# Fewer, larger register loads, packed bank numbers and eight PSUM banks in a graph kernel, with half of a layer's products moved to an earlier loop

## The chip, the cores and the metric

The kernel runs on one core of a Trainium2 chip. The metric is the device time of one execution in microseconds (us), the median of several runs. TensorE is called PE here, VectorE DVE, ScalarE ACT, GpSimd POOL and SyncE SP. Each engine has a sequencer, which works through its own list of instructions: it loads registers, computes addresses, waits for semaphores and hands the work on to the engine.

## The reference, cut to what matters

The reference is a stack of four graph layers over 6250 nodes of 48 features and 206250 directed edges. What the change touches is the first layer, a Chebyshev filter of order 16, and the preparation for it:

```python
tx_prev = node_emb
out = tx_prev @ weights[0]
tx = lhat(node_emb)              # lhat: weighted sum over the neighbours
out = out + tx @ weights[1]
for k in range(2, K):            # K = 16
    tx_new = 2.0 * lhat(tx) - tx_prev
    out = out + tx_new @ weights[k]
    tx_prev, tx = (tx, tx_new)
return jax.nn.relu(out + bias)
```

The kernel evaluates this sum in another order, in which each feature matrix product is taken of the input: it first needs all 16 products x @ weights[k], a table called xw.

## The kernel before, in words

Nodes stand in 49 blocks of 128 (NB = 49, P = 128), edges in tiles of 128. The stages run one after another, each ended by a barrier of all engines.

**Sort** (`sort_edges`, from L180). SP loads the keys, fills the table sorted1 in HBM with blanks (53 transfers, L262), then clears sorted2 (L264) and loads x (L266). DVE marks each edge's blocks, 16 tiles per instruction (`marks16`, L461 by its helper), into a ring of U = 4 buffers, and PE counts block pairs with 16 small matmuls per instruction of DVE (`histogram`, L360). There are 101 such steps (NH). When they are done, DVE copies the counts (L482), and the main loop over 404 groups of 4 tiles begins; there POOL writes each record to its place by indirect DMAs (L301), once SP's fills have landed.

**Pairs** (`pair_tables`, from L596). DVE computes a table of (tile, destination block) pairs. PE has the matmuls that this needs (L691, L696, L709, L714), and between them, as filler, all products of x with W: for each of 49 blocks a transpose of x (L674) and two matmuls of 384 columns (`x_times_w`, L684); ACT copies the transposed block (L723) and the two results (L733), and every 7 blocks issues a DMA to xw (L737). SP loads W in 16 small DMAs (L845) and, once the table is ready, writes it out and loads it back into the tile `tabs` (L850 to L859). POOL gathers node embeddings (L665).

**Build** (`build_counts`, from L885). The counts matrix is built in PSUM. It works on 568 chunks (NCH) of 4 pairs. For each pair DVE makes two one-hot tiles: at_src (128 x 128, L1058) and at_dst (128 x 512, L1059), in a ring of HOTS = 4 chunks. PE multiplies them into a PSUM bank of 512 columns (L955). For a finished bank ACT copies it out (L989), sets it to zero (L978) and counts up s_free; POOL casts it to 8 bits (L1032); ACT issues DMAs of the rows (L999) and, every four rows, of the 8-bit strips (L969). Which tile a pair reads and which bank it goes to are numbers in `tabs`: DVE's sequencer loads 8 of them per two chunks (L1054), PE's 10 (8 bank offsets and two values of s_free to wait for), ACT's 13 per row. The loads are made by the helper `values` (its TENSOR_LOAD instructions carry L878), from 16-bit elements. A row of the matrix has JB = 13 column groups; group b uses bank b % 8 in every row, so that PE can be 5 groups ahead of ACT's clearing. DVE waits with s_pair for PE to have finished the chunk four before; PE waits with s_hot for DVE's chunk and with s_free for ACT's.

After it come the layers. The edge loops of layers 1 and 2 also use `values`, to load 4 numbers of 32 bits each from `block_of`.

Of the kernel before, what the change touches and what calls it, by code (L numbers as in the profile page):

```python
# [15 lines left out]
P = 128  # L16
N = 6250
D = 48
# [32 lines left out]
NH = T // H16  # L51
assert NH * H16 == T and NH % 4 == 1 and NT <= TW

# [52 lines left out]
def gnn_kernel(nc, h, out):  # L106
# [14 lines left out]
    with ctx:  # L121
# [24 lines left out]
        with ExitStack() as c1:  # L146
            tab = lambda name, w: sb(name, [NB, w], F32, c1)
            cnt, start1, ends = tab("cnt", NB), tab("start1", NB), tab("ends", 2)
            lower = sb("lower", [P, P], F32, c1)
            ones = sb("ones", [P, P], F32, c1)  # L150
            sort_edges(nc, h, sb, (r_row, weight, lane, place2), (cnt, start1, ends, lower, ones), x_sb, eye,
                       sorted1, sorted2, passed)
            tabs = sb("tabs", [P, PE_ROW * KB * P // LOADS], I16, c1)
            doff = sb("doff", [P, NCH * CHUNK], F32, c1)
            pair_tables(nc, h, sb, (cnt, start1, ends, lower, ones), block_of, eye, tabs, doff, dram, x_sb, xw, (z_table, u_table, e_parts), passed)
            build_counts(nc, sb, tabs, doff, sorted1, counts, strips8, outdeg, many, edges2, passed)
# [22 lines left out]
def sort_edges(nc, h, sb, edges, tables, x_sb, eye, sorted1, sorted2, passed):  # L179
# [8 lines left out]
    with stage(nc, "sort") as (sem, c1):  # L188
# [5 lines left out]
        relation = sb("relation_s", [P, T], I32, c1)  # L194
        half_pi = sb("half_pi_s", [P, 1], F32, c1)
# [30 lines left out]
        rank = c1.enter_context(nc.psum_tensor("rank", [P, 512], F32))  # L226

# [23 lines left out]
        with nc.Block() as block:  # L251
            @block.sync
            def _(sp):
# [3 lines left out]
                sp.dma_start(relation[:, :], h["relation"]).then_inc(s_edge, 16)  # L257
                sp.wait_ge(s_fill, 2)
# [7 lines left out]
                sp.dma_start(x_sb[:, :, :], h["x"]).then_inc(s_xin, 16)  # L266
# [43 lines left out]
            def _(act):  # L310
# [30 lines left out]

                copies(0, 0)
# [6 lines left out]
                loop(act, body)  # L349

            @block.tensor
            def _(pe):
# [68 lines left out]

                turn(0, 0, 0)
# [169 lines left out]
PE_ROW = 16  # L592
# [3 lines left out]
def pair_tables(nc, h, sb, tables, block_of, eye, tabs, doff, dram, x_sb, xw, node_tables, passed):  # L596
# [12 lines left out]
    with stage(nc, "pairs") as (sem, c1):  # L609
# [18 lines left out]
        turned = sb("turned_tab_p", [P, P], I16, c1)  # L628
        pe_rows = sb("pe_rows_p", [P, P // LOADS, PE_ROW], I16, c1)
        turned_f = sb("turned_off_p", [P, P], F32, c1)  # L630
        ps = c1.enter_context(nc.psum_tensor("pair_ps", [P, 2048], F32))
        CB, HK = 7, K // 2
# [10 lines left out]
        w_y = sb("w_y", [D, K, D], F32, c1)  # L643
# [4 lines left out]
        s_wy, s_turn_y, s_xT_y, s_y_mm, s_y_out = sem("s_wy"), sem("s_turn_y"), sem("s_xT_y"), sem("s_y_mm"), sem("s_y_out")  # L648
# [3 lines left out]
        with nc.Block() as block:  # L652
# [17 lines left out]
            def _(pe):  # L670
                def turn(b):
                    if b > 1:
                        pe.wait_ge(s_xT_y, b - 1)
                    nc.tensor.transpose(turned_y[b % 2][0:D, 0:P], x_sb[:, b, :], eye[:, :]).then_inc(s_turn_y, 1)  # L674

                def x_times_w(lo, hi):
                    for b in range(lo, hi):
                        if b + 1 < NB:
                            turn(b + 1)
# [18 lines left out]
                pe.wait_ge(s_wy, 16 * K)  # L698
                turn(0)
                x_times_w(0, 4)  # L700
                pe.wait_ge(s_tab, 2)
                ended_before(0)
                x_times_w(4, 8)
                pe.wait_ge(s_tab, 3)
                ended_before(1)
                x_times_w(8, 14)
# [5 lines left out]
                x_times_w(14, 28)  # L712
                pe.wait_ge(s_tab, 5)
                nc.tensor.transpose(ps[:, 0:P], packed[:, :, :].rearrange("p n b -> p (n b)"), eye[:, :]).then_inc(s_mat, 1)  # L714
                x_times_w(28, NB)

            @block.scalar
            def _(act):
# [6 lines left out]
                for b in range(NB):  # L725
                    if b + 1 < NB:
# [8 lines left out]
                    if b % CB == CB - 1:  # L735
                        act.wait_ge(s_y_out, 2 * (b + 1))
                        act.dma_start(xw.rearrange("k p b o -> p k (b o)")[:, :, c * CB * D:(c + 1) * CB * D],  # L737
                                      y_rows[:, v, :, :]).then_inc(s_y_kept[v], 16)
                act.wait_ge(s_y_kept[0], 16 * 4)
                act.wait_ge(s_y_kept[1], 16 * 3)  # L740

            @block.vector
            def _(dve):
# [21 lines left out]
                for n in range(2):  # L765
# [40 lines left out]
                step(v.tensor_scalar(jm[:, :], jj[:, :], float(JB - 1), None, ALU.min))  # L806
                step(v.tensor_copy(j_i[:, :], jm[:, :]))
                step(v.tensor_scalar(j_i[:, :], j_i[:, :], 7, 9, ALU.bitwise_and, ALU.logical_shift_left))
                step(v.tensor_copy(packed[:, 1, :], j_i[:, :]))
                step(v.tensor_scalar(jm[:, :], jm[:, :], 1.0, None, ALU.add))  # L810
                step(v.scalar_tensor_tensor(packed[:, 2, :], got[:, :, 2 * JB:LOAD].rearrange("p b o -> p (b o)"), float(JB),
                                            jm[:, :], ALU.mult, ALU.add))
# [3 lines left out]
                step(v.memset(pe_rows[0:KB, :, :], 0))  # L816
                of = lambda n: ps[n * KB:(n + 1) * KB, 0:P].rearrange("b (c u) -> b c u", u=LOADS)
                step(v.tensor_copy(pe_rows[0:KB, :, 0:LOADS], of(1)))
                for n in range(LOADS // CHUNK):
                    last_of = (n + 1) * CHUNK  # L820
                    step(v.tensor_copy(pe_rows[0:KB, :, LOADS + n:LOADS + n + 1], of(2)[:, :, last_of - 1:last_of]))
# [15 lines left out]
            def _(sp):  # L837
# [5 lines left out]
                for j in range(K):  # L843
                    k = K - 1 - j
                    sp.dma_start(w_y[:, j, :], h["w0"][k % 2 * D:(k % 2 + 1) * D, k // 2, :]).then_inc(s_wy, 16)  # L845
# [10 lines left out]
                sp.dma_start(tabs[0:1, :], t_pe.rearrange("c w -> (c w)").unsqueeze(0)).then_inc(s_loaded, 16)  # L856
# [26 lines left out]
def build_counts(nc, sb, tabs, doff, sorted1, counts, strips8, outdeg, many, edges2, passed):  # L883
# [8 lines left out]
    with stage(nc, "build") as (sem, c2):  # L892
# [35 lines left out]
        with nc.Block() as block:  # L928
# [12 lines left out]
            def _(pe):  # L941
# [16 lines left out]
                pe.wait_ge(s_free, NB * JB + 5)  # L958
# [4 lines left out]
            def _(act):  # L963
                act.sem_inc(s_free, 5)
# [7 lines left out]
                def bank(b):  # L972
                    return acc[:, (b % 8) * BANK:(b % 8) * BANK + width(b)]

                def clear(n, b):

                    act.wait_ge(s_evac, n)
                    nc.scalar.activation(bank(b), none[:, 0:width(b)], ACT.Copy).then_inc(s_free, 1)  # L978

                def body(i, s, half, r, sends):  # L980
                    at = values(nc, mybir.EngineType.Activation, tabs[64:65, bass.ds(s * H16, JB)], NCH + HOTS)
                    for b in range(JB):
# [6 lines left out]
                        nc.scalar.activation(wide[:, b * BANK:b * BANK + w], bank(b), ACT.Copy,  # L989
                                             accum_out=part[:, bass.ds(s, 1), b:b + 1].rearrange("p o b -> p (o b)")  # L990
                                             ).then_inc(s_evac, 1)
                        if b > 0:
                            clear(s * JB + b, b - 1)
                        elif not isinstance(s, int) or s > 0:
                            clear(s * JB, JB - 1)
# [13 lines left out]
                clear(NB * JB, JB - 1)  # L1009
# [28 lines left out]
            def _(dve):  # L1038
# [11 lines left out]
                def chunks(i):  # L1050
                    for v in range(HOTS):
                        c = i * HOTS + v
                        if v % 2 == 0:
                            tile = values(nc, mybir.EngineType.DVE, tabs[32:33, bass.ds(c * CHUNK, LOADS)], NT - 1)  # L1054
                        wait_alone(dve, s_pair, c + 1, passed_dve)
                        for u in range(CHUNK):
                            of = ends[:, bass.ds(tile[v % 2 * CHUNK + u], 1), :].rearrange("p o f -> p (o f)")
# [1293 lines left out]
```

## Time and profile before

| | us |
|---|---|
| median of 3 runs (11351.14 to 11358.33) | 11357.57 |
| the profiled execution, its own time | 11346.73 |
| its span | 11345.0 |
| PE / DVE / POOL / ACT busy in the span | 8428.8 / 5652.9 / 6858.0 / 2450.2 |

The profile is of one execution. Busy times are of the engines themselves; register loads, branches and semaphore waits of a sequencer are not counted as busy. "Idle before" is the engine's idle time ahead of an instruction, with what ended it; "issue" means that the profile shows nothing that it waited for. The stretches that the change touches are the histogram (about 22 to 197 us), the pairs stage (about 2358 to 2562) and the build stage (about 2562 to 4206).

### The profile page before, as it was taken

Reading aid. Unit: us, or ns where it says so; the run is one execution under the profiler, and the core shown is the slowest. Engines: PE = TensorE matmul, PEld = TensorE weight load, DVE = VectorE, ACT = ScalarE, POOL = GpSimd, SP = SyncE. Lnnn points to the kernel's source line nnn. Section 1 sums busy time; section 2 is a strip of 40 time slices with the busy share of each in tenths; the row PEclk is TensorE's granted clock in tenths of the full one; section 3 lists DMA queues with packets and bytes.
Section 4 is the critical chain, followed back from the end, with each engine's and each line's share of the span. In section 5 each row is a group of like instructions: output and inputs, shape, how many; then the busy total and the mean of one; then the engine's idle time right before and its main releaser. Section 6 shows DMA issues by size and latency. Waiting matters only on the chain. (4 is left out here: it accounts for less than half of the span.)

```text
span 11345.0 us, 242830 instructions
## 1 busy us (share of the span) xinstructions
PE 8428.8 (74%) x66830; PEld 6975.0 (61%) x66831; DVE 5652.9 (50%) x21485; ACT 2450.2 (22%) x7438; POOL 6858.0 (60%) x7282
## 2 busy tenths in 40 slices
PE   5888888885555559999999979999997633333336
PEld 4666666641111129999999978889886433333336
DVE  8444444427788872222222266666665244444433
ACT  1333333324444430000000022222222000000000
POOL 2777777742222227767677467777774377777770
PEclk9999999996666669999999955555555555555557
DMA  4111111134444338888888822222222111111124
GB/s 168 32 32 32 32 32 32 32 81 143 155 157 152 128 135 275 267 265 266 266 267 263 263 46 51 51 51 50 51 51 36 37 21 21 21 21 21 21 20 144
DMA packets 845608, 1188.51 MB, mean 105 GB/s; under 512 B 454989, under 2 KB 670942, under 8 KB 838318
## 3 DMA queue, kind: packets, MB, share of 16 engines
q1 hardware_dynamic: 295888, 785.90, 22.1%
q0 software_dynamic: 211744, 150.26, 7.4%
q10 hardware_dynamic: 337728, 249.09, 7.3%
q8 instruction: 150, 2.46, 0.1%
q14 instruction: 98, 0.80, 0.0%
HBM read 877.76 MB, written 306.90 MB: 104 GB/s over the span
## 5 line engine op out<-in xcount | busy, mean ns | idle before, releaser
L1231 PE MATMUL acc<-parts,cbuf 128*128 128x144 bf16 x36015 | 2266.8, 227 | 52.1 <-DVEq L1311 28.2
L1231 PEld LDWEIGHTS acc<-parts,cbuf 128*128 128x128 fp8e4 x36015 | 2265.7, 98 | 53.1 <-issue 53.1
L301 POOL DMA_INDIRECT sorted<-record_s,row_s x1616 | 1638.1, 1014 | 704.6 <-issue 701.9
L2267 POOL DMA_INDIRECT sorted<-record2c,row2c x1616 | 1568.9, 971 | 661.3 <-issue 513.8
L1415 POOL DMA_INDIRECT got<-r_table,ring x1668 | 1585.6, 951 | 511.9 <-issue 473.3
L1415 POOL DMA_INDIRECT got<-u_table,ring x1668 | 1582.6, 949 | 515.1 <-issue 390.9
L1791 PE MATMUL sum<-got,onehot 128*128 128x48 f32 x3336 | 800.8, 415 | 1313.9 <-issue 953.2
L1791 PEld LDWEIGHTS sum<-got,onehot 128*128 128x128 f32 x3336 | 742.8, 328 | 1372.0 <-issue 993.5
L955 PE MATMUL acc_b<-at_dst,at_src 128*128 128x512 bf16 x2272 | 894.9, 555 | 743.2 <-DVE at_dst L1059 319.5
L1032 POOL CAST narrow_b<-wide_b 128x512 fp8e4<-128x512 f32 (+1 forms) x637 | 417.6, 658 | 1225.1 <-ACT wide_b L989 1222.6
L955 PEld LDWEIGHTS acc_b<-at_dst,at_src 128*128 128x128 bf16 x2272 | 280.6, 123 | 1357.5 <-issue 1327.1
L1059 DVE TENSOR_SCALAR at_dst<-lanes_b,doff,ends_b 128x512 bf16<-128x512 f16 x2272 | 977.3, 430 | 0.0
L1348 DVE TENSOR_REDUCE y<-acc 128x192 f32<-128x576 f32 x210 | 133.6, 678 | 1622.6 <-PE acc L1231 1622.6
L1058 DVE TENSOR_SCALAR at_src<-lanes_b,ends_b 128x128 bf16<-128x128 f16 x2272 | 692.6, 305 | 306.8 <-issue 227.0
L408 PE MATMUL found<-nxt_s,hotT_s 49*128 49x98 f32 x3232 | 816.4, 431 | 0.0
L1824 DVE TENSOR_TENSOR agg<-agg,sum 128x48 f32 x1668 | 339.8, 204 | 909.3 <-PE sum L1791 730.4
L1587 PEld LDWEIGHTS sum_p<-msg,onehot 128*128 128x128 f32 x3336 | 732.8, 322 | 4.5 <-DVE msg L1683 1.8
L408 PEld LDWEIGHTS found<-nxt_s,hotT_s 49*128 49x128 f32 x3232 | 717.2, 324 | 5.9
L1587 PE MATMUL sum_p<-msg,onehot 128*128 128x49 f32 x3336 | 717.8, 387 | 0.4
L520 DVE TENSOR_TENSOR prod_s<-found,hot_s 128x392 f32<-128x392 f32 x404 | 229.0, 567 | 710.8 <-PE found L408 710.8
L989 ACT ACTIVATE wide_b<-acc_b 128x512 f32<-128x512 f32 (+1 forms) x637 | 363.3, 570 | 949.5 <-PE acc_b L955 643.2
L382 PE MATMUL turned_s<-eye_b_s,hot_s 128*98 128x128 bf16 x1620 | 268.6, 320 | 393.8 <-DVE hot_s L461 393.8
(317 smaller groups left out, 12746.1 us busy)
## 6 DMA issues: line engine op xcount, KB each, us to landing
cbuf<-strips SPq DMA_DIRECT2D x784, 784.0 KB
counts<-wide_b ACTq DMA_DIRECT2D x98, 768.0 KB, 3.2
counts<-wide_b ACTq DMA_DIRECT2D x49, 1024.0 KB
strips<-narrow_b ACTq DMA_DIRECT2D x12, 3136.0 KB, 13.1
sorted<-fill_s SPq DMA_DIRECT2D x53, 688.0 KB
rec_b<-sorted SPq DMA_DIRECT2D x106, 344.0 KB
rec<-sorted SPq DMA_DIRECT2D x421, 86.0 KB
record_s<-in_attr ACTq DMA_DIRECT2D x404, 80.0 KB, 2.4
```

Source lines behind the costliest of these rows:

```text
L301: pool.indirect_dma_start(out=sorted1, out_offset=bass.IndirectOffsetOnAxis(ap=row[:, u, j:j + 1].bitcast(U32), axis=0), in_=record[:, u, ...
L408: mm = nc.tensor.matmul(found[v][:, j * BK:(j + 1) * BK], hotT32[:, v, j * P:(j + 1) * P], nxt[:, u, j, :], start=True, stop=True)
L955: mm = nc.tensor.matmul(acc[:, bass.ds(at[v % 2 * CHUNK + u], BANK)], at_src[:, v, u, :], at_dst[:, v, u, :], start=False, stop=True, skip ...
L989: nc.scalar.activation(wide[:, b * BANK:b * BANK + w], bank(b), ACT.Copy, accum_out=part[:, bass.ds(s, 1), b:b + 1].rearrange("p o b -> p ...
L1032: nc.gpsimd.tensor_copy(narrow[:, half, 4 * b:4 * b + n, r * P:(r + 1) * P], wide[:, b * BANK:b * BANK + n * P].rearrange("p (j c) -> p j ...
L1058: nc.vector.tensor_scalar(at_src[:, v, u, :], lanes[:, 0:P], of[:, 1:2], None, ALU.is_equal)
L1059: mark = nc.vector.tensor_scalar(at_dst[:, v, u, :], lanes[:, :], doff[:, bass.ds(c * CHUNK + u, 1)], of[:, 0:1], ALU.add, ALU.is_equal)
L1231: mm = nc.tensor.matmul(of_strip(p, u, 0, W3), cbuf[:, u, s * P:(s + 1) * P], parts[:, slot, s, :], start=(s == 0), stop=(s == NB - 1))
L1415: pool.indirect_dma_start(out=got[:, slot, j, :], out_offset=None, in_=table, in_offset=bass.IndirectOffsetOnAxis(ap=ring[:, ring_slot, j: ...
L1587: mm = nc.tensor.matmul(sum_p[:, j * MW:(j + 1) * MW], onehot[:, u, j, :], msg[:, u % 2, j, :], start=True, stop=True)
L1791: mm = nc.tensor.matmul(sum_p[u % 2][:, j * D:(j + 1) * D], onehot[:, u, j, :], got[:, u, j, :], start=True, stop=True)
L2267: pool.indirect_dma_start(out=self.out, out_offset=bass.IndirectOffsetOnAxis(ap=self.row[:, b, t:t + 1].bitcast(U32), axis=0), in_=self.re ...
```

## The change

Three things. First, in the build stage the tables are loaded into registers once per four chunks, 16 pairs, in place of once per two: DVE's sequencer loads 16 registers in one TENSOR_LOAD (8 before), and PE's loads 8 (10 before). For that, the bank numbers of 4 pairs are packed, 3 bits each, into one 16-bit word, and PE's sequencer takes each out with a shift and a mask. Second, groups go round all eight banks over row ends: group b of row s is in bank (13 s + b) % 8, and the lead of PE over ACT's clearing is 8 groups, not 5. Third, of the 49 blocks of x times W, the first 24 (BX) are computed in the histogram's loop, one block in each iteration of four steps, by PE and ACT; the transposes there use PSUM of `grown`, the products that of `alike`. SP's loads of x and W move to the front of the sort stage, ahead of the fills, and W stays in SBUF until the pairs stage, where 25 blocks are left, sent in DMAs of 5 blocks. DVE has three more small instructions for packing in the pairs stage, and PE's points at which the table's matmuls come in are moved to (2, 4, 7, 13) blocks of the 25.

```diff
+BX = 24
+YB = 4
@@ sort_edges, sync
+                sp.dma_start(x_sb[:, :, :], h["x"]).then_inc(s_xin, 16)
+                for j in range(K):
+                    k = K - 1 - j
+                    sp.dma_start(w_y[:, j, :], h["w0"][k % 2 * D:(k % 2 + 1) * D, k // 2, :]).then_inc(s_wy, 16)
                 sp.wait_ge(s_fill, 2)
...
-                sp.dma_start(x_sb[:, :, :], h["x"]).then_inc(s_xin, 16)
@@ sort_edges, scalar
+                def keep_product(b, n, v, at):
+                    wait_alone(act, s_y_mm, 2 * b + n + 1, passed_act)
+                    nc.scalar.activation(y_rows[:, v, n * HK:(n + 1) * HK, bass.ds(at * D, D)],
+                                         y_ps[n][:, 0:HK * D].rearrange("p (k o) -> p k o", o=D), ACT.Copy).then_inc(s_y_out, 1)
+                act.wait_ge(s_xin, 16)
+                for c in range(BX // YB):
+                    v = c % 2
+                    if c > 1:
+                        act.wait_ge(s_y_kept[v], 16 * (c // 2))
+                    with act.Fori(0, YB) as i:
+                        b = i + c * YB
+                        nc.scalar.activation(x_c[:, :], x_sb[:, bass.ds(b, 1), :].rearrange("p b f -> p (b f)"), ACT.Copy
+                                             ).then_inc(s_xc, 1)
+                        wait_alone(act, s_turn_x, b + 1, passed_act)
+                        nc.scalar.activation(xT_s[:, :], turned_x[0:D, 0:P], ACT.Copy).then_inc(s_xT, 1)
+                        for n in range(2):
+                            keep_product(b, n, v, i)
+                    act.wait_ge(s_y_out, 2 * YB * (c + 1) + 2)
+                    act.dma_start(xw.rearrange("k p b o -> p k (b o)")[:, :, c * YB * D:(c + 1) * YB * D],
+                                  y_rows[:, v, :, :]).then_inc(s_y_kept[v], 16)
@@ sort_edges, tensor
-                with pe.Fori(0, NH // U - 1) as i:
-                    for v in range(U):
+                with pe.Fori(0, BX) as i:
+                    histogram(i * U + 1, 1, False, False)
+                    wait_alone(pe, s_xc, i + 1, passed_pe)
+                    nc.tensor.transpose(turned_x[0:D, 0:P], x_c[:, :], eye[:, :]
+                                        ).then_inc(s_turn_x, 1)
+                    for v in range(1, U):
                         histogram(i * U + v + 1, (v + 1) % U, False, False)
+                        if v > 1:
+                            x_times_w(i, v - 2)
@@ build_counts, tensor
-                        if v % 2 == 0:
+                        if v == 0:
                             at = values(nc, mybir.EngineType.PE,
-                                        tabs[0:1, bass.ds(i * (HOTS // 2 * PE_ROW) + v // 2 * PE_ROW, LOADS + 2)], 7 * BANK)
-                        wait_alone(pe, s_free, at[LOADS + v % 2], passed_pe)
+                                        tabs[0:1, bass.ds(i * (HOTS // 2 * PE_ROW), HOTS // 2 * PE_ROW)], 8 ** CHUNK - 1)
+                        word = at[v // 2 * PE_ROW + v % 2]
+                        wait_alone(pe, s_free, at[v // 2 * PE_ROW + LOADS // CHUNK + v % 2], passed_pe)
                         wait_alone(pe, s_hot, c + 1, passed_pe)
                         for u in range(CHUNK):
-                            mm = nc.tensor.matmul(acc[:, bass.ds(at[v % 2 * CHUNK + u], BANK)], at_src[:, v, u, :],
+                            bank = ((word << (9 - 3 * u)) if u < 3 else word) & (7 * BANK)
+                            mm = nc.tensor.matmul(acc[:, bass.ds(bank, BANK)], at_src[:, v, u, :],
                                                   at_dst[:, v, u, :], start=False, stop=True, skip_group_check=True)
@@ build_counts, scalar
-                act.sem_inc(s_free, 5)
+                act.sem_inc(s_free, 8)
...
-                def bank(b):
-                    return acc[:, (b % 8) * BANK:(b % 8) * BANK + width(b)]
+                def bank(row, b):
+                    at = (row * JB + b) % 8 * BANK
+                    return acc[:, at:at + width(b)]
@@ build_counts, vector
-                        if v % 2 == 0:
-                            tile = values(nc, mybir.EngineType.DVE, tabs[32:33, bass.ds(c * CHUNK, LOADS)], NT - 1)
+                        if v == 0:
+                            tile = values(nc, mybir.EngineType.DVE, tabs[32:33, bass.ds(c * CHUNK, HOTS * CHUNK)], NT - 1)
```

## Rows read from the trace of the kernel before

**Rows 1.** Busy time by stretch: span, then us busy (instructions) per engine, granted clock, DMA share, GB/s.
```profile
25.00:195.00 170.00, 88.97 (x1591) 76.38 (x1588) 169.97 (x103) 0.00 (x0) 0.00 (x0) 1.00 0.52 213
2358.00:2562.00 204.00, 182.45 (x330) 79.91 (x330) 32.04 (x64) 56.68 (x147) 55.08 (x53) 1.00 0.45 114
2572.00:4203.00 1631.00, 893.01 (x2269) 280.14 (x2270) 1326.31 (x4647) 703.63 (x1907) 417.33 (x636) 0.66 0.40 142
```

**Rows 2.** Groups of DVE in the build stretch: count, busy us, mean ns, idle before.
```profile
L1059 DVE TENSOR_SCALAR at_dst<-lanes_b,doff,ends_b 128x512 bf16<-128x512 f16 x2272 | 977.3, 430 | 0.0
L1058 DVE TENSOR_SCALAR at_src<-lanes_b,ends_b 128x128 bf16<-128x128 f16 x2272 | 692.6, 305 | 306.8 <-issue 227.0 <-PE acc_b L955 78.7
```

**Rows 3.** Waits of PE in the build stretch: us in total, times, longest.
```profile
PE acc_b L955 <- DVE at_dst L1059: 319.5, 190, 7.5
PE acc_b L955 <- ACT acc_b L978: 231.7, 104, 12.6
```

**Rows 4.** Instructions on `tabs`: count, ns min/median/max, first and last start.
```profile
L878 PEldq TENSOR_LOAD <-tabs x284: 2382/2402/9798, 2563.4 to 4198.4; - x142
L878 DVEq TENSOR_LOAD <-tabs x284: 1823/1954/8354, 2569.5 to 4196.3; - x142
L878 ACTq TENSOR_LOAD <-tabs x49: 2971/3654/10502, 2563.2 to 4144.3; - x49
```

**Rows 5.** The same of `block_of`, four registers each, in layers 1 and 2.
```profile
L878 DVEq TENSOR_LOAD <-block_of x834: 339/343/401, 6591.0 to 11067.1; - x167
```

**Rows 6.** Timeline of DVE in the build stage: start, us, instruction, idle before it.
```profile
3103.32 0.26 DVE L1058 TENSOR_SCALAR at_src<-lanes_b,ends_b 128x128 bf16<-128x128 f16 x1 [0.33 <-issue]
...
4198.51 0.26 DVE L1058 TENSOR_SCALAR at_src<-lanes_b,ends_b 128x128 bf16<-128x128 f16 x1 [0.93 <-PE acc_b L955]
```

**Rows 7.** Timeline of the pairs stage: two transposes of PE one block apart, and the first.
```profile
2449.52 0.41 PE L674 MATMUL turned_y<-eye,x_sb 128*48 128x128 f32 x1
2452.72 0.41 PE L674 MATMUL turned_y<-eye,x_sb 128*48 128x128 f32 x1
...
2369.75 0.62 PE L674 MATMUL turned_y<-eye,x_sb 128*48 128x128 f32 x2 [3.57 <-DMA w_y<-in_w]
```

**Rows 8.** The end of the pairs stage, and the landing time of its transfers.
```profile
2551.98 0.38 ACTq L737 DMA_DIRECT2D xw<-y_rows  x1
2562.02 0.56 POOL L1018 IOTA lanes_b<- 128x512 f16 x1 [125.82 <-POOLq L96]
...
DMA to landing us min/median/max: 9.0/9.7/21.1
```

**Rows 9.** SP and POOL in the pairs stage: the table's first store, its last, the gathers.
```profile
2486.93 0.32 SPq L850 DMA_DIRECT2D t_off<-turned_off_p  x1
2503.60 0.40 SPq L862 DMA_DIRECT2D u_table<-u_rest  x1
...
L665 POOL DMA_INDIRECT of_node<-z_table,kind x49: 940/944/4184, 2370.3 to 2435.3; - x49
```

**Rows 10.** Timeline of the histogram: one step, the last step and what follows.
```profile
189.47 0.90 PE L360 MATMUL found<-hot_s 128*49 128x49 bf16 x16 [0.80 <-DVE hot_s L461]
191.17 0.89 PE L360 MATMUL found<-hot_s 128*49 128x49 bf16 x16 [0.81 <-DVE hot_s L461]
...
196.72 0.20 DVE L482 COPY cnt<-found 49x49 f32<-49x49 f32 x1 [0.16 <-DVE cutoff_s L478]
```

**Rows 11.** A copy of ACT in the pairs stage.
```profile
2445.16 0.49 ACT L733 ACTIVATE y_rows<-y_ps 128x384 f32<-128x384 f32 x1 [1.27 <-PE y_ps L684]
```

**Rows 12.** DMA issues of SP: the first fill, x, W; and POOL's first put.
```profile
3.36 84.84 SPq L262 DMA_DIRECT2D sorted<-fill_s  x53
92.40 1.52 SPq L266 DMA_DIRECT2D x_sb<-in_x  x1
...
2361.15 7.41 SPq L845 DMA_DIRECT2D w_y<-in_w  x16
...
212.99 1.14 POOL L301 DMA_INDIRECT sorted<-record_s,row_s  x1 [203.81 <-issue]
```

More of the change, by code:

```diff
@@ L51 @@
 NH = T // H16
+BX = 24
+YB = 4
+assert NH == 4 * (BX + 1) + 1 and BX % (2 * YB) == 0 and (NB - BX) % 5 == 0
 assert NH * H16 == T and NH % 4 == 1 and NT <= TW
@@ L150, in gnn_kernel @@
             ones = sb("ones", [P, P], F32, c1)
-            sort_edges(nc, h, sb, (r_row, weight, lane, place2), (cnt, start1, ends, lower, ones), x_sb, eye,
+            w_y = sb("w_y", [D, K, D], F32, c1)
+            sort_edges(nc, h, sb, (r_row, weight, lane, place2), (cnt, start1, ends, lower, ones), x_sb, w_y, xw, eye,
                        sorted1, sorted2, passed)
-            tabs = sb("tabs", [P, PE_ROW * KB * P // LOADS], I16, c1)
+            tabs = sb("tabs", [P, KB * P], I16, c1)
             doff = sb("doff", [P, NCH * CHUNK], F32, c1)
-            pair_tables(nc, h, sb, (cnt, start1, ends, lower, ones), block_of, eye, tabs, doff, dram, x_sb, xw, (z_table, u_table, e_parts), passed)
+            pair_tables(nc, h, sb, (cnt, start1, ends, lower, ones), block_of, eye, tabs, doff, dram, x_sb, w_y, xw, (z_table, u_table, e_parts), passed)
             build_counts(nc, sb, tabs, doff, sorted1, counts, strips8, outdeg, many, edges2, passed)
@@ L176, in _, with sort_edges @@
                     sp.wait_ge(s_o, 16)
-def sort_edges(nc, h, sb, edges, tables, x_sb, eye, sorted1, sorted2, passed):
+def sort_edges(nc, h, sb, edges, tables, x_sb, w_y, xw, eye, sorted1, sorted2, passed):
     passed_sp, passed_act, passed_dve, passed_pe, passed_pool = passed
@@ L226, in sort_edges @@
         rank = c1.enter_context(nc.psum_tensor("rank", [P, 512], F32))
+        turned_x, y_ps = grown, alike
+        HK = K // 2
+        s_wy, s_xc, s_turn_x, s_xT, s_y_mm, s_y_out = sem("s_wy"), sem("s_xc"), sem("s_turn_x"), sem("s_xT"), sem("s_y_mm"), sem("s_y_out")
+        s_y_kept = [sem(f"s_y_kept{v}") for v in range(2)]
         s_keys, s_edge, s_xin = sem("s_keys"), sem("s_edge"), sem("s_xin")
@@ L349, in _ @@
                 loop(act, body)
+                for v in range(2):
+                    act.wait_ge(s_y_kept[v], 16 * (BX // YB // 2))
             @block.tensor
@@ L589, in _, with pair_tables @@
                 dve.wait_ge(s_place2, NG)
-PE_ROW = 16
+PE_ROW = 2 * (LOADS // CHUNK)
 I16 = mybir.dt.uint16
-def pair_tables(nc, h, sb, tables, block_of, eye, tabs, doff, dram, x_sb, xw, node_tables, passed):
+def pair_tables(nc, h, sb, tables, block_of, eye, tabs, doff, dram, x_sb, w_y, xw, node_tables, passed):
     cnt, start1, ends, lower, ones = tables
@@ L673, in turn @@
                         pe.wait_ge(s_xT_y, b - 1)
[L674 removed]
+                    nc.tensor.transpose(turned_y[b % 2][0:D, 0:P], x_sb[:, BX + b, :], eye[:, :]).then_inc(s_turn_y, 1)
                 def x_times_w(lo, hi):
                     for b in range(lo, hi):
[L678 removed]
+                        if b + 1 < NX:
                             turn(b + 1)
@@ L724, in _ @@
                 turned_of(0)
-                for b in range(NB):
-                    if b + 1 < NB:
+                for b in range(NX):
+                    if b + 1 < NX:
                         turned_of(b + 1)
@@ L988, in body @@
                         w = width(b)
-                        nc.scalar.activation(wide[:, b * BANK:b * BANK + w], bank(b), ACT.Copy,
+                        nc.scalar.activation(wide[:, b * BANK:b * BANK + w], bank(half * ROWS + r, b), ACT.Copy,
                                              accum_out=part[:, bass.ds(s, 1), b:b + 1].rearrange("p o b -> p (o b)")
@@ L992, in body @@
                         if b > 0:
-                            clear(s * JB + b, b - 1)
+                            clear(s * JB + b, half * ROWS + r, b - 1)
                         elif not isinstance(s, int) or s > 0:
-                            clear(s * JB, JB - 1)
+                            clear(s * JB, half * ROWS + r - 1, JB - 1)
                         for q, (lo, hi) in enumerate(QUARTERS):
```

73 lines of the change are left out of this document (45 added, 28 removed).

## The prediction

> **What bounds the kernel now.** I read the stretches that the change touches one by one, since the stages are separated by barriers and each has its own limit: first the busy time by stretch, then the waits, then the timeline. In the histogram DVE is busy in 169.97 of 170 us; PE has 88.97 [rows 1]. There DVE is the bound, and a step takes 1.70 us, 0.90 of it PE's [rows 10]. In the pairs stage PE is busy 182.45 of 204 us and everything else is far below [rows 1]: PE is the bound, and most of its work is the 49 blocks of x times W, 3.20 us apart [rows 7]. In the build stage no engine is busy all the time; the reader should add up DVE: 1326.3 us busy [rows 1] and 306.8 us idle before at_src [rows 2] make 1633 of the 1631 us. All idle time of DVE thus stands before at_src, and nowhere is it idle before at_dst: that is where its sequencer is in a register load or in the wait for PE. The view of the waits says "issue" for 227.0 us and PE for 78.7 [rows 2]. I read these 78.7 as the load's too: the last gap of this kind ends at 4198.51 and is said to be PE's [rows 6], but DVE's last load begins at 4196.3 and takes 1.8 to 2.0 us, so it ends at about 4198.2 [rows 4]. PE on its side waits for DVE 319.5 us and for ACT's clearing 231.7 [rows 3]; but what PE loses there is given back by the ring of four chunks as long as DVE does not stand. So the build stage is DVE's: its instructions, plus 306.8 / 284 = 1.08 us of idle time for each register load.
>
> **The pairs stage.** Removed are 24 blocks of 49, on PE's path: 24 x 3.20 = 76.7 us [rows 7]. W is in SBUF already, so PE's wait of 3.57 us for it goes [rows 7]. At the end the stage waits for the last transfer: issue at 2551.98, next stage at 2562.02, landing 9.7 us [rows 8]. It now carries 5 blocks, not 7: at 5/7 of the landing time 2.8 us less (bounds 0 and 2.8; I take 2.8, as the transfer is that much smaller). Is something late next? PE's part would end near 2470. The table is stored from 2486.93 and the last store is at 2503.60, 16.7 us [rows 9]; with 12 blocks before the transpose fewer it is stored near 2438 and through by about 2459. The gathers end at 2436 [rows 9]. Both are inside. The three added DVE instructions lie in that same slack. Sum: -83 us (bounds -80 and -84).
>
> **The histogram.** Added per four steps are one block on PE and four copies on ACT, which is idle there [rows 1]. DVE needs 4 x 1.70 = 6.81 us for four steps; PE's free time in them is 4 x 0.80 = 3.2 us [rows 10], and a block costs 3.20 [rows 7]. The cover is exactly used up, and the handshake is not in it: PE may not transpose the next block until ACT has copied the last product (0.49 us [rows 11]), passed the end of its loop and copied x, about 1.3 us together, while PE has one step of 0.90 to do. I take 0.45 us a block, 24 x 0.45 = 11, and 1 us at each of six issues of a DMA, 6 more. Against that, DVE's last two instructions before the counts are waited for only from 196.56 on, 2.9 us after PE's last step ended at 193.76 [rows 10], and PE catches up in the last four steps, 4 x 0.80 = 3.2. So +11; I take +10 (bounds 0, if the block fits, and +30, if the handshake costs 1 us). The 17 loads moved ahead of the fills on SP take 1.52 + 7.41 = 8.9 us to issue; the fills were issued until 88 and are needed at 213 [rows 12], so this and the 9.4 MB that ACT adds are hidden with over 100 us to spare.
>
> **The build stage, DVE's loads.** Before, 284 loads of 8 registers; now 142 of 16. What does a load of 16 cost? Rows 4 have 8 registers at 1.82, 10 at 2.38 and 13 at 2.97 us: 0.228, 0.238 and 0.229 us per register, on three engines, nearly through the origin. So a load of 16 takes twice one of 8: 2 x 1.954 = 3.91 us at the median. Nothing is saved in loading. What is lost is cover: when the sequencer begins a load, the engine has a queue of instructions left to work off. On average it hides 1.95 - 1.08 = 0.87 us of a load; at one load of 1.8 us only 0.33 us of idle time is seen [rows 6], so it hid 1.5. This is hidden once per load, and half the loads means half the cover. Between two loads there are now 16 pairs, so the queue will be fuller; I take 1.0, nearer to the mean. Idle time: 142 x (3.91 - 1.0) = 413 us against 306.8: +106 us, I take +105. Bounds: with 1.5 hidden 142 x 2.41 = 342, +35. If the price follows the line through DVE's own 4 registers (0.343 [rows 5]) and 8, 0.40 us per register, a load of 16 takes 5.2 us: 142 x 4.2 = 594, +287. If it does not depend on the number (4 registers of 32 bits at 0.343 say that something other than the number can count), 142 loads at 1.08: 153, -153.
>
> One page of the Trainium skill speaks against this change. "Runtime: NRT & Kernel Launch", section "Instruction fetch mechanics", says that a load of registers costs about 200 ns for each register even in bulk. The trace agrees for 16-bit elements (228 ns [rows 4]) and not for the four of 32 bits (86 ns each [rows 5]). By that price a load of 16 is 3.2 us, idle time 142 x 2.2 = 312, and the sum at the end would be 11290.
>
> **The build stage, the rest.** PE's loads fall from 284 of 10 registers to 142 of 8; its sequencer gets a shift and a mask for most pairs. PE is idle for 1631 - 893 = 738 us [rows 1], 0.32 us per pair, and loses some 400 us of loads (284 x 2.40 against 142 x 8 x 0.23), so both edits come out at nothing on DVE's path. If that cover were gone, every 0.1 us per pair would cost 227 us, but PE would first have to eat up the 738. Eight banks lead instead of five shorten PE's 231.7 us of waits for ACT [rows 3]; nobody gets that time, as DVE does not wait for PE. Bounds: -79 (all of the 78.7 is real) and 0; I take 0.
>
> **Sum**: -83 + 10 + 105 = +32 us on the profiled execution's own 11346.7, that is 11379. The median of the runs shown, 11357.6, is 10.9 above it: 11390.
>
> **The rivals.** (a) The queue hides 1.5 us of each load, as in rows 6. The build stage then pays +35, the sum is -38: 11320, faster. The point from which the sign turns: +73 in the build stage, which is 1.24 us hidden. For it: the row, and 16 pairs in which the queue can fill. Against: the mean over 284 loads is 0.87. (b) The wait for PE is real: the eight banks and PE's shorter loads take DVE's 78.7 away, 11390 - 79 = 11311. Against it stands the gap at 4198.51. (c) A load has a fixed part. By the 4 registers it is at most 0.34 us: 16 take 3.57, 142 x 2.57 = 365, +58, sum -15: 11343. The Trainium skill's "DMA: Bandwidth & Descriptors", section "Latency and other measured facts", gives a `tensor_load` a floor of about 600 ns that unrolling four times amortizes; by that figure a load of 16 is 3.3 us and the sum 11305. Rows 5, with whole loads in 0.343 us, do not bear that size out. (d) The price of a load does not depend on the number of registers: -83 + 10 - 153, 11131. Against it stand the three rows of rows 4. (e) The steeper line: +287, the sum +214: 11572.
>
> **How the numbers follow.** Chances: forecast 0.36, (a) 0.20, (b) 0.10, (c) 0.10, (d) 0.12, (e) and other costs above 11410, a PE-bound histogram among them, 0.12. The predicted time is the forecast's, 11390. The range 11290 to 11510 takes in (a), (b), (c) and part of (e), and leaves out (d) and the rest of (e), some 0.18. What a measurement of this kernel can tell from no change is 0.2%, 23 us. Slower by more: the forecast and (e), 0.48. Within it: (c) and the upper edge of (a), 0.16. Faster: the rest of (a), (b) and (d), 0.36.
>
> **What the profile after would show.** DVE's TENSOR_LOAD on `tabs`: 142 of them with a median near 3.9 us; (d) has 2, (c) 3.6, (e) 5.2. DVE's idle time before at_src in the build stage: near 410 us, against 340 for (a). The stage itself near 1750 us long, from 1644. The pairs stage near 121 us in place of 204, and the counts copied near 207 us in place of 197. PE's waits for ACT smaller and those for DVE larger. I am wrong if the build stage gets shorter, or if DVE shows gaps before at_src that are not at its loads.

## The result, and the profile after

The changed kernel takes 11252.91 us (median of 4 runs, 11250.15 to 11255.82), the kernel before in the same comparison 11356.43: a ratio of 0.991, 95% interval 0.9892 to 0.9927. It is 103 us faster, where 32 us slower was forecast (11390, range 11290 to 11510): wrong in sign, and outside the range. The profiled executions are 95.6 us apart (11345.0 and 11249.4). By the first start of each stage, the sort stage with the histogram got 11.5 us longer, the pairs stage 78.8 shorter (from 203.0 to 124.3), the build stage 32.0 shorter (from 1652.2 to 1620.2), and all that follows 3.7 longer. The forecast for the three was +10, -83 and +105.

Busy time by stretch of the kernel after (span, busy us of PE, PEld, DVE, ACT and POOL with counts, granted clock, DMA share, GB/s): the histogram, the pairs stage, the build stage. They answer to [rows 1].

```profile
22.00:207.00 185.00, 164.86 (x1736) 102.61 (x1736) 174.42 (x105) 33.65 (x95) 0.00 (x0) 1.00 0.66 254
2374.00:2494.00 120.00, 105.15 (x208) 48.69 (x208) 32.59 (x66) 29.52 (x75) 53.27 (x52) 0.50 0.60 113
2504.00:4103.00 1599.00, 903.04 (x2266) 246.04 (x2266) 1301.15 (x4645) 702.28 (x1907) 410.89 (x636) 0.69 0.41 145
```

DVE was busy for all but 0.03 us of the histogram's stretch in [rows 1]; now 10.6 of 185 us are missing. In the build stage busy time and idle time make the whole stretch again, 1301 and 300.

Groups of DVE in the build stretch of the kernel after, then waits of PE there (us in total, times, longest). They answer to [rows 2] and [rows 3].

```profile
L1119 DVE TENSOR_SCALAR at_src<-lanes_b,ends_b 128x128 bf16<-128x128 f16 x2271 | 681.9, 300 | 299.7 <-issue 150.6 <-PE acc_b L1015 149.1
...
PE acc_b L1015 <- DVE at_dst L1120: 460.2, 219, 12.0
PE acc_b L1015 <- ACT acc_b L1039: 103.3, 34, 9.2
```

The idle time before at_src is 299.7 us, not 413. All of it lies at DVE's register loads: each of its 142 gaps overlaps one of the 142 loads, as did all gaps before, so the prediction read that rightly. The "PE acc_b" in the view is the name of what ended the gap by the semaphores, not its cause. PE's waits moved as forecast, less for ACT and more for DVE.

Instructions on `tabs` of the kernel after (count, ns shortest/median/longest, first and last start), the answer to [rows 4].

```profile
L936 PEldq TENSOR_LOAD <-tabs x142: 1917/2752/8357, 2496.2 to 4095.8; - x142
L936 DVEq TENSOR_LOAD <-tabs x142: 3583/4342/11470, 2502.3 to 4092.1; - x142
```

A load of 16 registers costs at least 3.58 us and 4.34 at the median: the price per register held in the shortest load (3.58 / 16 = 0.224 us). So loads cost what I said or more, and still the engine did not wait longer. One load shows how. Timeline of DVE in the kernel after (start, us, instruction, idle before), around the load that runs from 3004.5 for 5.43 us, whose row stands first:

```profile
L936 DVEq TENSOR_LOAD <-tabs x1: 5430/5430/5430, 3004.5 to 3004.5; - x1
...
3006.70 0.17 DVE L1109 COPY ends_b<-rec_b 128x32 f32 x1
3010.26 0.26 DVE L1119 TENSOR_SCALAR at_src<-lanes_b,ends_b 128x128 bf16<-128x128 f16 x1 [3.38 <-issue]
```

When the load began, the engine still had work until 3006.88, 2.4 us. It was idle from there to 3010.26, 0.34 us after the load's end at 3009.92. So 2.4 of 5.43 us were hidden. Before the change the same thing happened, with less hidden on the mean: 1.36 us of a load, against 2.36 now (worked out below, at a_dve4).

### The profile page after: what moved, and what is told of

It reads as the page before. It is cut to its first block and busy times, and to the rows that moved or that the text cites. A ratio compares the mean times of both kernels' runs of the same rounds, so it can differ in the third digit from the quotient of the medians.

```text
span 11249.4 us, 246662 instructions
## 1 busy us (share of the span) xinstructions
PE 8421.7 (75%) x66829; PEld 6914.0 (61%) x66831; DVE 5631.9 (50%) x21488; ACT 2457.3 (22%) x7462; POOL 6849.1 (61%) x7282
## 3 DMA queue, kind: packets, MB, share of 16 engines
q8 instruction: 149, 2.44, 0.1%
## 5 line engine op out<-in xcount | busy, mean ns | idle before, releaser
L1015 PEld LDWEIGHTS acc_b<-at_dst,at_src 128*128 128x128 bf16 x2272 | 246.7, 109 | 1360.0 <-issue 1308.1
L1119 DVE TENSOR_SCALAR at_src<-lanes_b,ends_b 128x128 bf16<-128x128 f16 x2272 | 682.2, 300 | 299.7 <-issue 150.6
```

Of the source, the lines that this page charges most:

```text
L1015: mm = nc.tensor.matmul(acc[:, bass.ds(bank, BANK)], at_src[:, v, u, :], at_dst[:, v, u, :], start=False, stop=True, skip_group_check=True)
L1119: nc.vector.tensor_scalar(at_src[:, v, u, :], lanes[:, 0:P], of[:, 1:2], None, ALU.is_equal)
```

## The experiments

**What bounds the build stage.** After the result I had a new theory, called Sequencer in the expectations: DVE's sequencer, which hands instructions to the engine and executes the loads itself, waits for nobody; the stage is as long as its loads and its handing out together, and the engine only follows. Its rivals are Cover (the prediction's: the engine is the bound, and of each load a fixed part is hidden) and PE (the gain comes from eight banks and PE's shorter loads). For these kernels I added up, from the records of the trace, DVE's loads on the table and the rest of the time from its first load to its last (the rest is what remains; the test of the theory is whether it stays as other things change). The idle time is that of the rows' stretches:

```
kernel      DVE's loads     shortest, mean us   sum of loads   rest   idle before at_src   stage
before      284 x 8         1.82  2.44          693            936    307                  1652
b_move      284 x 8         1.82  2.48          704            934    323                  1662
b_dve16     142 x 16        3.58  4.51          641            974    307                  1644
a_dve8      284 x 8         1.82  2.41          686            934    301                  1643
a_bank5     142 x 16        3.58  4.43          630            965    303                  1622
after       142 x 16        3.58  4.47          635            958    300                  1620
a_dve4      568 x 4         0.94  1.33          754            970    413                  1744
a_dst256    142 x 16        3.58  5.00          710            918    523                  1656
a_dve32     142 x 16 wide   1.10  1.52          216           1183     73                  1430
a_both32    142 x 16 wide   1.10  1.51          214           1141     27                  1384
```

**b_move**, the kernel before with the move of the 24 blocks only; the build stage is the old one. It is made from the changed kernel: PE's loads, shown here, and likewise the packing, DVE's loads, the banks and the lead of five are set back.

```diff
 (from the changed kernel)
-PE_ROW = 2 * (LOADS // CHUNK)
+PE_ROW = 16
...
-                        if v == 0:
-                            at = values(nc, mybir.EngineType.PE, tabs[0:1, bass.ds(i * (HOTS // 2 * PE_ROW), HOTS // 2 * PE_ROW)], 8 ** CHUNK - 1)
+                        if v % 2 == 0:
+                            at = values(nc, mybir.EngineType.PE, tabs[0:1, bass.ds(i * (HOTS // 2 * PE_ROW) + v // 2 * PE_ROW, LOADS + 2)], 7 * BANK)
```

> The kernel before with only the 24 blocks of x times W and W's transfer moved into the histogram; the whole build stage as it was. Every theory: the histogram gains 11.5 us, the pairs stage loses 79, so 68 us less, 11289 us in place of 11357. If it comes out near 11253, the build stage got shorter only because of where the work before it lies (clock, memory), and none of the theories on the registers' loads is right.

Measured 11292.4 us, ratio 0.9944 (0.9927 to 0.9961): 65 less, of 68 expected (the histogram's 11.5 us count as longer in that sum). The other 39 us of the gain are the build stage's. By the starts of the stages it was 32: the same build code took 1652 us in the kernel before and 1662 here, with 11 us more in DVE's loads, so differences of the stage below some 10 us between two executions say little.

**b_dve16**, the kernel before with DVE's grouping only.

```diff
-                        if v % 2 == 0:
-                            tile = values(nc, mybir.EngineType.DVE, tabs[32:33, bass.ds(c * CHUNK, LOADS)], NT - 1)
+                        if v == 0:
+                            tile = values(nc, mybir.EngineType.DVE, tabs[32:33, bass.ds(c * CHUNK, HOTS * CHUNK)], NT - 1)
```

> The kernel before with one change: DVE loads 16 registers per 16 pairs in place of twice 8. Theory Sequencer (DVE's sequencer never waits, the stage is the sum of its loads and of what it dispatches; a load of 16 costs a little less than two of 8): the build stage changes by 0 to -57 us, 11300 to 11357, and the engine's idle time before at_src stays near 300 us. Theory Cover (the one of the prediction: of each load a fixed 0.9 to 1.0 us is hidden): +105 us, about 11460. Theory PE (eight banks and PE's shorter loads brought the gain, DVE's grouping costs): 11357 or more.

Measured 11342.86 us, ratio 0.9986 (0.9977 to 0.9996). Group of DVE in its build stretch, and its load:

```profile
L1058 DVE TENSOR_SCALAR at_src<-lanes_b,ends_b 128x128 bf16<-128x128 f16 x2272 | 686.6, 302 | 306.9 <-issue 163.3 <-PE acc_b L955 143.6
...
L878 DVEq TENSOR_LOAD <-tabs x142: 3583/4286/10734, 2570.2 to 4181.6; - x142
```

This is the edit for which I had forecast +105 us, alone: it gives -14 (and -23 beside PE's edits, from a_dve8 to the changed kernel). With half the loads the idle time is 306.9 us, as it was with twice as many.

**a_dve8** (the changed kernel with the opposite of that diff) and **a_dve4** (a load of 4 registers for each chunk, 568 in all: `tabs[32:33, bass.ds(c * CHUNK, CHUNK)]`).

> The changed kernel, but DVE loads twice 8 registers again; PE's packed words, its one load per 16 pairs and the eight banks stay. Theory Sequencer: 0 to +57 us on 11253, I expect about +25 (the loads' total goes up by 57, the queue that is full now and then gives 22 back). Theory Cover: the idle time falls by about 105 us or more, near 11150. Theory PE: the gain of PE's side stays, 11253 or less.

> The changed kernel, but DVE loads 4 registers for each chunk of 4 pairs: 568 loads in place of 142 of 16. Theory Sequencer: by the line through 1.82 us (8) and 3.58 us (16) a load of 4 takes at least 0.94 us, with about 0.4 us more on the mean; 568 x 1.4 = 786 us in place of 635, the full queue gives 15 to 20 back, 426 more pairs of register instructions cost about 40: the stage gets 100 to 200 us longer, 11350 to 11450. Theory Cover (some 0.9 to 1.4 us of every load are hidden behind the queue): four times as many loads hide four times as much, the idle time goes to near 0, 300 us less: about 10950.

Measured 11276.19 us (0.9931, 0.9914 to 0.9948) and 11380.82 us (1.0019, 1.001 to 1.0028): 23 and 128 us above the changed kernel. Theory Sequencer had put them at +25 and at +100 to +200, theory Cover 100 and 300 us below. DVE's load and its group in the build stretch of a_dve4:

```profile
L936 DVEq TENSOR_LOAD <-tabs x568: 943/948/4605, 2499.1 to 4221.9; - x190
...
L1118 DVE TENSOR_SCALAR at_src<-lanes_b,ends_b 128x128 bf16<-128x128 f16 x2266 | 662.2, 292 | 413.2 <-issue 309.3 <-PE acc_b L1015 98.5
```

Four times as many loads as in the changed kernel did not hide four times as much. The table has the reason. The hidden part is the mean load less the idle time per load: 1.33 - 413/568 = 0.60 us with 4 pairs between two loads, 2.44 - 307/284 = 1.36 with 8 (before), 4.47 - 300/142 = 2.36 with 16. It grows with the pairs, 0.15 to 0.17 us for each. The sequencer needs 936/2272 = 0.41 us a pair, the engine 1326/2272 = 0.58 [rows 1]: while nothing is loaded, the sequencer gets 0.17 us ahead with each pair, and that lead is what covers a load. So the number of loads nearly cancels out. What counts is the sum of the sequencer's work. That the rest is 934 to 936 us in all three kernels with loads of 8, whatever PE and the banks do, says that it waits for nobody there. With loads of 16 the rest is 958 to 974 us, though fewer register instructions are in it: the records now show the sequencer standing still between instructions, for more than 0.4 us each time and 15 us in all in the changed kernel, against 2.5 before. That fits a lead that has reached its end, with the queue to the engine full; with the engine relieved, in a_dst256 below, it is 2.7 us again.

**a_dst256**, the engine relieved and the sequencer not. It leaves out the counts of half of the columns: only 256 of the 512 columns of at_dst are computed.

```diff
-                            mark = nc.vector.tensor_scalar(at_dst[:, v, u, :], lanes[:, :],
+                            mark = nc.vector.tensor_scalar(at_dst[:, v, u, 0:BANK // 2], lanes[:, 0:BANK // 2],
```

> The changed kernel, but DVE's at_dst compares only the first 256 of its 512 columns (the other half of at_dst is zero and stays so, so the counts of those columns are left out). That takes about 0.2 us off each of 2272 instructions, 400 us and more of DVE's busy time, and nothing off what its sequencer has to do. Theory Sequencer: the stage gets shorter only by what the sequencer now waits for a full queue, 0 to 25 us: 11225 to 11260. Theory Cover (the engine is the bound, and the loads' uncovered part comes on top): 400 us shorter, 10850.

Measured 11273.79 us (2 runs; 0.993, 0.9911 to 0.995). Busy time of its build stretch, and the group:

```profile
2501.00:4136.00 1635.00, 872.59 (x2268) 243.99 (x2268) 1112.71 (x4647) 701.55 (x1907) 389.73 (x636) 0.72 0.40 142
...
L1120 DVE TENSOR_SCALAR at_src<-lanes_b,ends_b 128x128 bf16<-128x128 f16 x2272 | 619.1, 272 | 523.2 <-issue 443.2 <-PE acc_b L1015 80.0
```

DVE's busy time fell by 188 us (not by 400: I had overrated what the columns cost), and its idle time rose by 223. With less to do the engine only waits longer: it is not the bound. That the kernel even got 21 us slower neither theory had. The records put it on the loads, 710 us in place of 635, while the rest fell from 958 to 918. Why a load takes longer here (5.00 us on the mean, the shortest unchanged at 3.58) stays open.

**a_bank5**, the changed kernel with the banks numbered within a row, and a lead of five.

```diff
-                pe.wait_ge(s_free, NB * JB + 8)
+                pe.wait_ge(s_free, NB * JB + 5)
...
-                    at = (row * JB + b) % 8 * BANK
+                    at = b % 8 * BANK
```

> The changed kernel, but the banks are numbered within a row again and PE may lead ACT's clearing by five of them, not eight. Theory Sequencer and theory Cover: PE's waits for ACT grow, nobody gets that time, 11253 +- 10. Theory PE (the wait of DVE for PE was real): +30 to +79 us, 11283 to 11332.

Measured 11254.85 us (0.9911, 0.9895 to 0.9928), 2 us more than the changed kernel. Waits of PE in its build stretch:

```profile
PE acc_b L1015 <- ACT acc_b L1039: 179.6, 65, 11.8
```

PE waits 76 us longer for ACT than in the changed kernel, and the time is the same: the 2 us lie inside the spread of the runs. The 149.1 us of waiting for PE that the view ascribes to DVE in the changed kernel are loads as well: in the records DVE's sequencer never stands at that semaphore for longer than 0.05 us there. In the kernel before it stands there for 2 us in all, in a_bank5 for 7. So eight banks take a few microseconds of waiting away, and show nothing in the time.

But PE's side is not without effect. From b_move to a_dve8 only PE's table and the banks differ, and that is -16 us (11292.4 to 11276.2); from b_dve16 to the changed kernel the build stage gets 23 us shorter by the same edits. How is open. In the first pair DVE's own loads take 18 us less in sum (704 and 686), but the kernel before, with b_move's build code, had 693. In the second pair they take 6 less (641 and 635) and the rest 16 less, 12 of which b_dve16 spent at PE's semaphore. No run shows where the loads of the two engines would meet.

**a_dve32 and a_both32**, the same tables with elements of 32 bits.

```diff
-    t_tile = dram("t_tile", (KB, P), I16)
+    t_tile = dram("t_tile", (KB, P), I32)
...
-        turned = sb("turned_tab_p", [P, P], I16, c1)
+        turned = sb("turned_tab_p", [P, P], I32, c1)
...
+            tiles32 = sb("tiles32", [P, NCH * CHUNK], I32, c1)
...
-                            tile = values(nc, mybir.EngineType.DVE, tabs[32:33, bass.ds(c * CHUNK, HOTS * CHUNK)], NT - 1)
+                            tile = values(nc, mybir.EngineType.DVE, tiles32[32:33, bass.ds(c * CHUNK, HOTS * CHUNK)], NT - 1)
```

> The changed kernel, but DVE's table of tile numbers has elements of 32 bits, not 16; still 142 loads of 16 registers. If the price goes by registers whatever their width, nothing changes: 11253. If elements of 32 bits are what made four registers cost 0.34 us, a load of 16 costs between 0.34 and 1.4 us in place of 4.5. Theory Sequencer: its sum falls from 1593 to between 985 and 1160 us, so that the engine becomes the bound with about 1300 us of instructions (or PE's side, whose sequencer has about 1310 us of work): the build stage near 1340, the kernel near 10970. Theory Cover: the 300 us of idle time before at_src go, also near 10960; a_dst256 tells the two apart, this one tells the price.

> As a_dve32, and PE's table has 32 bits as well (one more mask per chunk of four pairs on PE's sequencer, for the number it waits for). If DVE's instructions are the bound by then, within 10 us of a_dve32. If PE's sequencer is, its loads of 2.96 us go too, 142 x 2.5 = up to 355 us of PE's time, and the stage gets shorter until DVE's 1300 us are reached.

Measured 11060.89 us (0.9743, 0.9727 to 0.9759) and 11014.09 us (0.9702, 0.9686 to 0.9718). The loads of a_both32, then busy time of its build stretch and the group:

```profile
L937 PEldq TENSOR_LOAD <-tiles x142: 587/989/2673, 2492.2 to 3857.5; - x142
L937 DVEq TENSOR_LOAD <-tiles x142: 1096/1101/4001, 2498.0 to 3852.2; - x142
...
2500.00:3863.00 1363.00, 883.97 (x2267) 239.54 (x2267) 1335.14 (x4646) 695.37 (x1907) 431.09 (x636) 0.73 0.48 170
L1120 DVE TENSOR_SCALAR at_src<-lanes_b,ends_b 128x128 bf16<-128x128 f16 x2271 | 707.3, 311 | 27.2 <-PE acc_b L1016 16.0 <-issue 11.2
```

A load of 16 registers costs 1.10 us, not 3.58. Here the engine is the bound at last: busy for 1335 of 1363 us. In a_dve32 it was idle for 73 us, because PE's sequencer had become the next limit (DVE's stood 140 us at PE's semaphore in the records, 17 in a_both32). I had put a_dve32 near 10970, and it fell 90 short. 47 of these are PE's side, as a_both32 shows, which is that much faster. Most of the others are DVE's instructions: busy for 1332 us in a_dve32 and 1335 in a_both32, where I had counted with 1300.

**a_fills**: why the histogram costs 11.5 us. In the kernel after, waits of ACT in the histogram, then from the timeline of ACT its first store and the end of its first wait, and of SP the fills:

```profile
ACT x_c_s L368 <- DMA xw<-y_rows_s: 11.0, 2, 7.5
...
53.89 0.44 ACTq L375 DMA_DIRECT2D xw<-y_rows_s  x1
...
89.46 0.24 ACT L368 ACTIVATE x_c_s<-x_sb 128x48 f32 x1 [7.47 <-DMA xw<-y_rows_s]
...
11.75 92.87 SPq L277 DMA_DIRECT2D sorted<-fill_s  x53
```

The buffer of the store issued at 53.89 is free only at 89.46: 35.6 us, beside SP's fills, while the DMA engines move 383 to 421 GB/s until about 125 us. So SP is made to pause for ACT's stores:

```diff
-                with sp.Fori(0, NT // FILL) as j:
-                    sp.dma_start(rows[:, bass.ds(j * (FILL * R1), FILL * R1)], blank).then_inc(s_clear, 16)
+                for lo, hi, v, n in ((0, 22, 0, 1), (22, 34, 1, 1), (34, 44, 0, 2), (44, NT // FILL, 1, 2)):
+                    with sp.Fori(lo, hi) as j:
+                        sp.dma_start(rows[:, bass.ds(j * (FILL * R1), FILL * R1)], blank).then_inc(s_clear, 16)
+                    if hi < NT // FILL:
+                        sp.wait_ge(s_y_kept[v], 16 * n)
```

> The changed kernel, but SP stops its 53 fills of `sorted` after the 22nd, the 34th and the 44th until ACT's first, second and third store of xw have landed. In the changed kernel the histogram's blocks of x times W cost no time themselves (four steps take 6.83 us as before); the +11.5 us are ACT's two waits, 7.5 and 3.5 us, for stores that need up to 35 us beside the fills. If so, both waits go and the histogram is 11 us shorter: 11242. Rival (the handshake between PE, ACT and DVE costs it, as in the prediction): no change, 11253. Should the fills end after 213 us in this form, POOL's first put waits for them and it gets slower instead.

Measured 11238.73 us (0.9899, 0.9883 to 0.9916), 14 below the changed kernel. Timelines of SP and DVE:

```profile
12.22 115.10 SPq L278 DMA_DIRECT2D sorted<-fill_s  x53
...
198.53 0.20 DVE L540 COPY cnt<-found 49x49 f32<-49x49 f32 x1 [0.16 <-DVE cutoff_s L536]
```

The counts are copied at 198.53, against 208.27 in the kernel after and 196.72 before [rows 10]; no wait of ACT for a store is left. So 9.7 of the 11.5 us were this collision, and 1.8 remain. It accounts for 10 of the 14 us. Another 3 lie in the last transfer of the pairs stage, which no edit touches (see the pairs stage below).

**both32_fills**, the version that beats both kernels.

> The tables of DVE and PE with 32-bit elements and SP's fills that give way to ACT's stores, together. The two act in separate stages, so the gains add: 11014 - 14 = 11000 us.

Measured 11010.35 us (0.9693, 0.968 to 0.9706): 349 us below the kernel before in the same comparison (11359.28) and 243 below the changed one. It is 10 above the sum of the gains. The histogram's 9.5 us are there (the pairs stage starts at 2360.0 and not 2369.5), but the build stage came out 6 us longer and all that follows 7, which no edit touches; the two were measured on different chips, and the profiled execution of a_both32 was the fastest of its four.

## Why the prediction was wrong

- **The pairs stage**: -78.8 for -83. The removed blocks and the wait for W are right: PE's last matmul ends 112.5 us after the stage's start and 192.5 before, -80.0, where 80.3 were forecast. The term that was mis-sized is the last transfer, forecast 2.8 us shorter by its bytes. From its issue (2483.51) to the next stage (2494.77) it took 11.3 us, against 10.0 before [rows 8]. With the same code it took 11.2 to 11.4 in b_move, a_dve8 and a_bank5 and 8.2 to 8.7 in the six variants run after them: it varies by 3 us with the same code, and no run tells the effect of its bytes from that.
- **The histogram**: +11.5 for +10, which is luck: the steps to it are wrong. The handshake, taken as 0.45 us a block, cost nothing: between the stalls, DVE's four steps take 6.83 us with a block among them and 6.81 before. What cost 11 us is what I had called hidden. I had asked whether the fills would be late through ACT's stores, and not whether the stores would be late through the fills.
- **The build stage, DVE's loads**: -32 for +105. "I am wrong if the build stage gets shorter" stood in the prediction, and it did. This is the step that failed: "This is hidden once per load, and half the loads means half the cover". The cover is the sequencer's lead, and it grows with the pairs between two loads: 2.36 us with 16 and 1.36 with 8, where I had 1.0 and 0.87. (My 0.87 was also too low because it took the median load, 1.95, against a mean idle time; the mean load is 2.44.) Idle time per load therefore rose from 1.08 to 2.11 and stayed at 300 us in all. Behind the step stood a wrong bound: I took DVE's engine for it, since its busy and idle time fill the stage, but they fill it for any engine; a_dst256 shows that the sequencer was the bound. The price per register was right for the shortest load, 3.58 us for 16 x 0.228 = 3.65; but 142 means of 4.47 are 58 us less than 284 of 2.44, since what the loads take beyond their minimum grew from 0.62 to 0.89 us each, and not twofold.
- **PE's side**: 0 for -16 to -23, of which the banks' 0 was right. "Nobody gets that time" holds of PE's waits for ACT. Why PE's shorter loads make the stage shorter stays open.
- **The rivals**: (a), the queue hides more, was the right direction and still too small (1.5 us; 2.36). (b) falls: the banks are worth nothing (a_bank5), and DVE's sequencer stood at PE's semaphore for 2 us before the change, not 78.7. (c): the line through 4, 8 and 16 registers of 16 bits (0.94, 1.82, 3.58 us) has a fixed part of 0.06 us, so the load is hardly cheaper in bulk; its 3.57 us for 16 meets the shortest load, not the mean of 4.47. (d) named what the change did not use: "something other than the number can count" was the width of the element. With 32 bits 4, 8 and 16 registers cost 0.34, 0.59 and 1.10 us. (e) had a load of 16 at 5.2 us, where the median is 4.34 and the build stage got shorter.
- The Trainium skill, "Runtime: NRT & Kernel Launch", section "Instruction fetch mechanics", gives about 200 ns a register even in bulk, for loads from HBM. The loads here are from SBUF. The runs agree for elements of 16 bits (220 ns) and not for 32 (about 64 ns for each further one), and there the measurement decides. The Trainium skill, "DMA: Bandwidth & Descriptors", section "Latency and other measured facts", has a floor of about 600 ns for a `tensor_load`: four registers of 32 bits in 0.34 us lie below it.

## What to carry to other kernels

Where an engine's idle time stands at its loads of registers, compare its sequencer with it: add up the loads and the handing out per item, and if they fill the stage, the sum of the sequencer's work is what to cut, not the number of loads; up to the 16 pairs tried here, grouping them did not lose their cover. Try elements of 32 bits for values that go to registers: here they took the price of a load down to less than a third. When a transfer is moved beside others, ask in both directions who will be late.

## What the runs showed of the hardware

- The price of a register load: 0.22 us per register at 16 bits (0.94, 1.82 and 3.58 us for 4, 8 and 16), 0.064 for each further one at 32 bits (0.34, 0.59 and 1.10 us); all are the shortest loads seen. For the same numbers on the same engine, elements of 32 bits make a load 3.3 times cheaper (16 on DVE 3.58 and 1.10, 8 on PE 1.92 and 0.59 us).
- The view of the waits ascribed to PE 149 us of DVE's idle time that were its loads.
- DVE's sequencer ran ahead of its engine by about 0.17 us with each pair of instructions, and this lead hid 0.60, 1.36 and 2.36 us of a load after 4, 8 and 16 pairs.
- TensorE's granted clock was at its upper level (1.00, 2.4 GHz) in the histogram of the kernel after and at its lower one (0.50, 1.2 GHz) in the rest of the sort stage and in the pairs stage; in a_bank5 it stayed at the upper level through both, with the same program in the sort stage. The rows of the page with the granted clock in 40 slices, of the kernel after and of a_bank5:

```profile
PEclk8555555556667779999999955555555555555557
```

```profile
PEclk9999999997767779999999955555555555555557
```

The pairs stage started at 2370.5 and 2370.4 us and took 124.3 and 124.4: in these two stages the lower clock cost nothing. So it does not disturb the comparison with the kernel before, where it was at the upper level [rows 1].
